# Flamingo block on one core: reordered queries, feature splits and stream mixing on VectorE, one block for feed-forward and queries, exponential in PSUM

**Profiler page.** How to read it: one execution, slowest core, us unless ns; L and a number is a source line. 1 busy time by engine, 2 the same in 40 slices (tenths; PEclk the granted TensorE clock), 3 DMA queues, 4 the chain that set the end, 5 groups by cost and what they waited for, 6 DMA issues and landing times. The chain is left out here.

```text
span 1733.8 us, 26874 instructions
## 1 busy us (share of the span) xinstructions
PE 1565.1 (90%) x9112; PEld 1397.7 (81%) x9112; DVE 1194.1 (69%) x2756; ACT 873.6 (50%) x1785; POOL 484.9 (28%) x632
## 2 busy tenths in 40 slices
PE   4979999999999999999999999999749888589798
PEld 3979889889889989888988988977637688577597
DVE  7348668658758758887887887887369968426611
ACT  3223844754664673474474475367236534436532
POOL 3231102102102101101110211762057556256442
PEclk9989999999999999999999999999879988689999
DMA  6746022012011111012112212221564171123140
GB/s 208 172 110 166 21 61 57 17 53 69 17 48 51 35 52 51 23 42 56 40 25 56 57 31 52 76 87 36 197 169 138 55 238 46 44 93 114 55 133 29
DMA packets 120741, 133.35 MB, mean 77 GB/s; under 512 B 40562, under 2 KB 97010, under 8 KB 119298
## 3 DMA queue, kind: packets, MB, share of 16 engines
q1 hardware_dynamic: 120466, 131.68, 26.1%
q10 hardware_dynamic: 144, 0.00, 0.0%
HBM read 107.64 MB, written 26.00 MB: 77 GB/s over the span
## 5 line engine op out<-in xcount | busy, mean ns | idle before, releaser
L151 POOL TENSOR_TENSOR keep_c_lo<-keep_raw,keep_c_hi 128x256 fp32r<-128x256 f32 (+1 forms) x192 | 150.8, 815 | 812.5 <-ACT keep_c_hi L811 535.3
L1010 DVE TENSOR_TENSOR a_p_lo<-a_p,a_p_hi 128x400 fp32r<-128x400 f32 (+1 forms) x416 | 262.3, 637 | 113.4 <-ACT a_p_hi L826 110.2
L895 DVE TENSOR_REDUCE a_max<-a_ps 100x2 f32<-100x512 f32 (+1 forms) x448 | 259.3, 614 | 31.2 <-PE a_ps L1138 26.0
L821 ACT ACTIVATE a_p<-a_ps 128x400 f32<-128x400 f32 (+1 forms) x416 | 207.0, 498 | 69.3 <-PE a_ps L32 34.8
L826 ACT ACTIVATE a_p_hi<-a_p 128x400 fp32r<-128x400 f32 (+1 forms) x416 | 223.9, 538 | 27.0 <-PE a_ps L32 0.7
L775 ACT ACTIVATE a_k_hi<-a_ps 96x256 fp32r<-96x256 f32 (+3 forms) x288 | 109.4, 380 | 163.6 <-PE a_ps L32 160.1
L1138 PE MATMUL a_ps<-a_k_hi,a_q_hi 96*100 96x256 f32 (+1 forms) x768 | 167.7, 288 | 9.9 <-DVE a_max L895 6.8
L30 PE MATMUL a_ps<-keep_c_hi,keep_wkv 128*128 128x256 f32 (+1 forms) x576 | 167.6, 291 | 8.9 <-PEq L309 8.8
L1418 POOL TENSOR_TENSOR t_c_lo<-t_feats,t_c_hi 128x256 fp32r<-128x256 f32 (+1 forms) x184 | 122.9, 708 | 182.8 <-ACT t_c_hi L1411 86.2
L886 DVE TENSOR_TENSOR a_k_lo<-a_ps,a_k_hi 96x256 fp32r<-96x256 f32 (+3 forms) x288 | 121.5, 422 | 71.5 <-ACT a_k_hi L775 65.5
L775 ACT ACTIVATE a_v_hi<-a_ps 128x384 fp32r<-128x384 f32 (+1 forms) x104 | 51.0, 491 | 227.5 <-PE a_ps L32 227.5
(11 more groups left out here) (295 smaller groups left out, 3662.4 us busy)
## 6 DMA issues: line engine op xcount, KB each, us to landing
keep_raw<-in_ctxT SPq DMA_DIRECT2D x40, 512.0 KB, 4.1
t_feats<-in_ctxT SPq DMA_DIRECT2D x16, 1024.0 KB, 5.5
t_feats<-in_ctxT SPq DMA_DIRECT2D x8, 840.0 KB, 6.6
t_feats<-in_wgT SPq DMA_DIRECT2D x20, 256.0 KB, 3.6
t_feats<-in_wuT SPq DMA_DIRECT2D x20, 256.0 KB, 3.9
t_feats<-in_wdT SPq DMA_DIRECT2D x20, 256.0 KB, 4.5
a_scale<-recip_scratch SPq DMA_DIRECT2D x32, 150.0 KB, 2.7
q_hi_scratch<-q_q_hi SPq DMA_DIRECT2D x24, 150.0 KB, 2.5
```

Source lines behind the costliest of these rows:

```text
L151: last = nc.gpsimd.tensor_tensor(keep["c_lo"][:, slot, k, 0:n], keep["raw"][:, k, 0:n], keep["c_hi"][:, slot, k, 0:n].bitcast(F32), ALU.su ...
L821: nc.scalar.activation(p[0:n, g % 2, :], ps[0:n, S0 + g % 3, 0:G * T], ACT.Exp, scale=scale).then_inc(exp_done, 1)
L895: nc.vector.tensor_reduce(maxima[:, heads[0]:heads[-1] + 1, c], ps[0:T, S0 + n % 3, 0:len(heads) * CHUNKS[c][1]].rearrange("p (h k) -> p h ...
L1010: nc.vector.tensor_tensor(p_lo[0:n, s % RING, :], p[0:n, s % 2, :], p_hi[0:n, s % RING, :].bitcast(F32), ALU.subtract).then_inc(p_lo_ready, 1)
```

**Old kernel.**

| what | before |
|---|---|
| median of three runs | 1740.59 us (1736.7 to 1741.36) |
| the profiled execution | 1735.57 us, span 1733.8 us |
| busy: TensorE, VectorE, ScalarE, GpSimd | 1565.1, 1194.1, 873.6, 484.9 us |
| 20 to 100 us (queries): TensorE busy of 80 us, clock | 59.56 us, 0.92 |
| 1250 to 1295 us (start of the late stages): TensorE busy of 45 us, clock | 16.24 us, 0.65 |
| 1395 to 1485 us (first feed-forward half): TensorE, VectorE busy of 90 us, clock | 75.44, 68.71 us, 0.90 |
| 1485 to 1535 us (queries of the second half): TensorE busy of 50 us, clock | 36.52 us, 0.68 |

**Computes.**

```python
# x: 8 batches x 100 rows x 512; ctx: 8 x 1444 x 512
x = x + tanh(g_xattn[0]) * L0_xattn(layernorm(x), ctx)  # 16 heads, 4 KV heads of 96; keys are ctx and x
x = x + tanh(g_ffn[0])   * L0_ffn(layernorm(x))         # four streams of 128, mixed by 4x4 Sinkhorn matrices
x = x + tanh(g_xattn[1]) * L1_xattn(layernorm(x), ctx)  # one head of 512, values are ctx
x = x + tanh(g_ffn[1])   * L1_ffn(layernorm(x))         # (silu(x Wg) * (x Wu)) Wd, inner size 1376

# in L0_ffn:
H_res = (1 - g) * I + g * sinkhorn(logits)              # per row, 50 iterations
x_mixed = einsum('btij,btjc->btic', H_res, x_streams)
y_distributed = einsum('btc,btn->btnc', y, H_post)
return x_mixed + y_distributed
```

**Patch.** The query groups run first over the first half of the rows with two weight blocks; the turned rows are rounded by ScalarE and split by VectorE straight from PSUM, and the second half is turned after the third group. The query scratch is laid out head by head, so that a store writes runs of four batches where it wrote runs of one, and a load of one batch reads shorter runs. The exponential of the first attention is written back to its PSUM bank, four such banks are in rotation, and both of its consumers read PSUM. At the start of the late stages VectorE splits all three chunks of batch 0's features, GpSimd starts with batch 1 and waits for the stream rows only after it, and the loads are reordered. VectorE alone mixes the four batches, in 80 scalar_tensor_tensor operations, with up to 18 side steps after a chunk of the feed-forward instead of 12. The block of queries becomes the tail of the feed-forward's block (its code moves unchanged into methods, with other PSUM banks).

```diff
-Q_GROUPS = [(kv, j, half) for kv in range(WB) for half in range(2) for j in range(QP)]
+Q_GROUPS = [(kv, j, half) for kvs in ((0, 1), (2,), (3,)) for half in range(2) for kv in kvs for j in range(QP)]
+TURN_AFTER, WQ_LO_AT, WQ_HI_AT, CHUNKS_AT, CHUNK1_LOAD = 2, {6: 2, 12: 3}, {3: 2, 6: 3}, {6: 0, 14: 1}, 8
+TURN_BANKS = (0, 1, 6, 7)
...
-                        sp.dma_start(to[:, batches, kv * G + j, :], rows[0:HD]).then_inc(q_stored[slot], 16)
+                        sp.dma_start(to[:, kv * G + j, batches, :], rows[0:HD]).then_inc(q_stored[slot], 16)
...
+                round_block(0)
+                round_latents(range(B // 2))
+                round_block(1)
+                keep_latents(range(B // 2))
+                root(1)
+                for i in range(NQ):
+                    round_queries(i)
+                    if i == TURN_AFTER:
+                        round_latents(range(B // 2, B))
+                        keep_latents(range(B // 2, B))
...
-                        dve.wait_ge(xnT_ready, b + 1)
-                        nc.vector.tensor_copy(xnT_hi[:, :, cols], xnT[:, :, cols]).then_inc(xnT_hi_ready, 1)
                         dve.wait_ge(xnT_hi_ready, b + 1)
-                        nc.vector.tensor_tensor(xnT_lo[:, :, cols], xnT[:, :, cols], xnT_hi[:, :, cols].bitcast(F32),
-                                                ALU.subtract).then_inc(xnT_lo_ready, 1)
...
+                        nc.vector.tensor_tensor(xnT_lo[:, :, cols], ps[:, TURN_BANKS[b % 4], 0:NK * T].rearrange("p (k t) -> p k t", t=T),
+                                                xnT_hi[:, :, cols].bitcast(F32), ALU.subtract).then_inc(xnT_lo_ready, 1)
...
-                    pe.wait_ge(xnT_lo_ready, (half + 1) * (B // 2) if kv == 0 else B)
-                    pe.wait_ge(wq_lo_ready[kv % 2], kv // 2 + 1)
+                    pe.wait_ge(xnT_lo_ready, (half + 1) * (B // 2))
+                    pe.wait_ge(wq_lo_ready[kv // 2], kv % 2 + 1)
...
-                        act.wait_ge(p_lo_ready, STEPS * b + max(g - 1, 0))
-                        nc.scalar.activation(p[0:n, g % 2, :], ps[0:n, S0 + g % 3, 0:G * T], ACT.Exp,
-                                             scale=scale).then_inc(exp_done, 1)
+                        bank = ps[0:n, S0 + g % S_BANKS, 0:G * T]
+                        nc.scalar.activation(bank, bank, ACT.Exp, scale=scale).then_inc(exp_done, 1)
...
-                        nc.scalar.activation(p_hi[0:n, g % RING, :], p[0:n, g % 2, :], ACT.Copy).then_inc(p_hi_ready, 1)
+                        nc.scalar.activation(p_hi[0:n, g % RING, :], bank, ACT.Copy).then_inc(p_hi_ready, 1)
...
-                        nc.vector.tensor_tensor(p_lo[0:n, s % RING, :], p[0:n, s % 2, :],
+                        nc.vector.tensor_tensor(p_lo[0:n, s % RING, :], ps[0:n, S0 + s % S_BANKS, 0:G * T],
...
-                    pe.wait_ge(exp_done, STEPS * b + max(g - 2, 0))
+                    pe.wait_ge(p_lo_ready, STEPS * b + max(g - S_BANKS + 1, 0))
...
-SIDE_EARLY, SIDE_MORE, SIDE_FEED = 12, (1, 7, 8, 11), 12
+SIDE_START = 6
+SIDE_EARLY, SIDE_MORE, SIDE_FEED = 12, (1, 7, 8, 11), 18
...
-            if i == HB - 1:
-                dve.wait_ge(self.y_done, POOL_OPS)
-            else:
-                while self.chunk < MIX_CHUNKS[i]:
-                    dve = yield True
-                for j in range(STREAMS):
-                    dve.wait_ge(self.terms_ready, STREAMS * (STREAMS * i + j + 1))
-                    dve.wait_ge(self.side_done, side)
-                    nc.vector.tensor_tensor(streams, streams, self.terms[j], ALU.add).then_inc(self.side_done, 1)
+            for j in range(STREAMS + 1):
+                of = self.xn[0:T, i, j * SW:(j + 1) * SW].bitcast(F32) if j < STREAMS else self.y[:, i, :]
+                for r in range(STREAMS):
+                    by = self.h_res[:, i, r, j:j + 1] if j < STREAMS else keep["h_pp"][:, HB + i, 1, r:r + 1]
+                    if j:
+                        dve.wait_ge(self.side_done, side - STREAMS + 1)
+                    nc.vector.scalar_tensor_tensor(out=streams[:, r, :], in0=of, scalar=by, in1=streams[:, r, :],
+                                                   op0=ALU.mult, op1=ALU.add).then_inc(self.side_done, 1)
...
-            if half == 0 and f in MIX_CHUNKS:
-                self.scalar_terms(act, MIX_CHUNKS.index(f))
-            if half == 0 and f == MIX_CHUNKS[-1]:
+            if half == 0 and f == NFC - 1:
                 self.root_of(act, slice(0, HB), HB + 1)
...
+                t.load_features(sp, first + 1, 0)
+                load_rows(0, slice(0, HB))
+                for c in range(1, NSB):
                     t.load_features(sp, first + 1, c)
+                load_rows(1, slice(HB, B))
...
-                pool.wait_ge(t.c_ready, 1)
-                t.split_features(pool, nc.gpsimd, first, 1)
-                t.split_features(pool, nc.gpsimd, first, 2)
-                pool.wait_ge(t.rows_in[1], 48)
+                pool.wait_ge(t.c_ready, NSB)
                 for b in batches[1:]:
                     t.pool_features(pool, b)
+                    if b == first + 1:
+                        pool.wait_ge(t.rows_in[1], 48)
...
-                t.beside(dve, SIDE_EARLY)
+                for c in range(1, NSB):
+                    t.beside(dve, SIDE_START)
+                    t.split_features(dve, nc.vector, first, c)
...
-                t.pool_mixing(pool, HB - 1)
+                t.pool_queries(pool)
...
+                t.vector_queries(dve)
...
-        query_half(t)
...
-        q_hi, q_lo = (dram(n, [HD, B, H, T]) for n in ("q_hi_scratch", "q_lo_scratch"))
+        q_hi, q_lo = (dram(n, [HD, H, B, T]) for n in ("q_hi_scratch", "q_lo_scratch"))
```

More of the change, by code:

```diff
@@ L335, in _ @@
                         rows = q[:, slot, :].bitcast(F32).rearrange("d (b t) -> d b t", t=T)
-                        sp.dma_start(to[:, batches, kv * G + j, :], rows[0:HD]).then_inc(q_stored[slot], 16)
-                        sp.dma_start(to[32 * j:32 * (j + 1), batches, kv * G + G - 1, :], rows[HD:128]).then_inc(q_stored[slot], 16)
+                        sp.dma_start(to[:, kv * G + j, batches, :], rows[0:HD]).then_inc(q_stored[slot], 16)
+                        sp.dma_start(to[32 * j:32 * (j + 1), kv * G + G - 1, batches, :], rows[HD:128]).then_inc(q_stored[slot], 16)
                 sp.wait_ge(small_loaded, 16)
@@ L348, in _ @@
                                         fill=1.0, base=0, pattern=[[-1, 128]], channel_multiplier=1).then_inc(ident_ready, 1)
-                for j in (0, 2):
+                for j in (0, 1):
                     pool.wait_ge(wq_hi_ready, j + 1)
                     for of, to in packed_pieces(j):
-                        last = nc.gpsimd.tensor_tensor(to(wq_lo), of(wq), to(wq_hi).bitcast(F32), ALU.subtract)
+                        for k in range(NK):
+                            last = nc.gpsimd.tensor_tensor(to(wq_lo)[:, k], of(wq)[:, k], to(wq_hi)[:, k].bitcast(F32), ALU.subtract)
                     last.then_inc(wq_lo_ready[0], 1)
@@ L375, in round_block, with turned_rows, round_latents, keep_latents @@
                     last.then_inc(wq_hi_ready, 1)
[L377 to L392, removed]
+                def turned_rows(b):
+                    return ps[:, TURN_BANKS[b % 4], 0:NK * T].rearrange("p (k t) -> p k t", t=T)
+                def round_latents(batches):
+                    for b in batches:
+                        act.wait_ge(turned, b + 1)
+                        nc.scalar.activation(xnT_hi[:, :, b * T:(b + 1) * T], turned_rows(b), ACT.Copy).then_inc(xnT_hi_ready, 1)
+                def keep_latents(batches):
+                    for b in batches:
+                        act.wait_ge(xnT_lo_ready, b + 1)
+                        nc.scalar.activation(xnT[:, :, b * T:(b + 1) * T], turned_rows(b), ACT.Copy).then_inc(xnT_ready, 1)
+                def round_queries(i):
                     act.wait_ge(q_done, i + 1)
@@ L396, in _ @@
                     nc.scalar.activation(q_hi[:, i % QR, :], ps[:, 2 + i % 4, 0:HALF], ACT.Copy).then_inc(q_hi_ready, 1)
+                round_block(0)
[8 more added lines that the diff above has]
+                        keep_latents(range(B // 2, B))
+                    if i in WQ_HI_AT:
+                        round_block(WQ_HI_AT[i])
+                    if i == NQ // 2:
+                        act.wait_ge(small_loaded, 16)
+                        nc.scalar.activation(keep["tanh"][:, 0:4], keep["gates"][:, 0:4], ACT.Tanh).then_inc(gate_ready, 1)
+                        nc.scalar.activation(keep["gates"][:, 5:6], keep["gates"][:, 4:5], ACT.Exp, scale=-1.0).then_inc(gate_ready, 1)
             @block.vector
@@ L410, in split_latents, with normalise_rows @@
                         cols = slice(b * T, (b + 1) * T)
-                        dve.wait_ge(xnT_ready, b + 1)
-                        nc.vector.tensor_copy(xnT_hi[:, :, cols], xnT[:, :, cols]).then_inc(xnT_hi_ready, 1)
```

(131 more changed lines are left out.)

120 lines of the change are left out of this document (12 added, 108 removed).

**Effect.** The kernel now needs 2.8% less time.

The changed kernel takes 1690.68 us (median of four runs, 1688.8 to 1693.62) where the kernel before took 1738.64 us (median of four): a ratio of 0.9721, 95% interval 0.9707 to 0.9736. The profiled execution took 1690.17 us, its span is 1688.4 us. The forecast was minus 34 us; between the two profiled executions the last matmul moved by 45.7 us.

The account below looks back on a forecast made before the run. The prediction took TensorE to bound the kernel over most of the span, so only its waits could pay. Its terms, minus 11, 2, 10, 4 and 7 us, sum to minus 34 us: 1706 us, range 1690 to 1727.

Parts of the forecast that it names:

- Query stage: Query stage: starting on half the rows and longer store runs take 13 us off, a slower first load costs 2: minus 11 us.
- slower first load of queries: Query stage: the first load of queries was taken to be slower by 2 us, set against 13 us of gains.
- Longer runs in the stores should drain the rest sooner: End of query stage: longer store runs should shorten TensorE's 8.8 us wait for what its block still stores; no separate size.
- First attention: First attention: TensorE hardly waits, and the new wait asks nothing that weighing the values did not need already: minus 2 us.
- Start of the late stages: Start of the late stages: the 11.3 us wait for GpSimd's split comes from rows GpSimd waits for before batch 1: minus 10 us.
- First feed-forward half: First feed-forward half: VectorE mixes in 80 operations at 450 ns, needs about 86 us and nearly bounds the stretch: minus 4 us.
- The strongest rival: First feed-forward half: 80 operations at 1010 ns lose about 40 us, outweighing gains of about 25: 1755 us; slower given 0.07.
- Joining the blocks: Border after the first feed-forward half: joining two blocks saves their 4.2 us wait and some low clock: minus 7 us.

**Why the prediction was right, and what it got wrong.**

The kernel became faster by 48 us (1738.64 to 1690.68 us, ratio 0.9721, interval 0.9707 to 0.9736) because TensorE, which bounds it, stands still less in five places: 15.4 us in the query stage, 10.8 us at the start of the late stages, 9.5 us in the first attention, 6.1 us at the border of the first feed-forward half and the next queries, and 3.3 us in that half. The forecast was 1706 us, within 1690 to 1727: the direction and four of the five places were right. The sum, 34 us, was 12 us short of the 45.7 us in the traces, nearly all of it in the query stage and the first attention, so that the measured time lies at the very edge of the range.

- **Query stage, forecast 11 us, measured 15.4: the size was off, and the reason only in part right.** The forecast credited the order of the groups, which starts on half of the rows, with removing the 9.3 us wait for their low parts. With the old order alone put back that wait was 3.0 us, the kernel took 1692.4 us, 1.7 us more, and the first attention started 0.3 us later. What sets the end of the stage is SyncE's stream of 96 stores, 477 ns each. By the traces it starts 7.1 us earlier and is 7.7 us shorter, 14.8 of the 15.4 us.
  - It starts at 32.86 us instead of 39.95 us, because VectorE needs 4.1 us for the turned rows instead of 13.9 us. Of those 13.9 us, 6.4 were lost beside GpSimd, where one split took 3.67 us instead of 0.57 us; split from PSUM the rows lose nothing beside it. This was read from the traces and not put back alone.
  - It has no hole. With the second context chunk loaded and rounded late again the kernel took 1698.37 us, 7.7 us more, SyncE stood from 58.76 to 63.47 us, and the first attention started 3.8 us later. The forecast had seen only the 3.6 us that TensorE waited for a query at the end of that hole, not VectorE's 9.8 us behind the load.
  - Its issues are shorter. With the old scratch layout the kernel took 1695.84 us, 5.2 us more, at 521 ns an issue.
  - The 2 us set aside for a slower first load of queries came to 0.4 us (2.2 against 1.8 us).
- **"Longer runs in the stores should drain the rest sooner" failed as a reading of the end of the stage.** TensorE waited 8.8 us there before and 9.1 us after. Its queries end earlier, but the stream of issues sets the end; the layout pays in that stream (with the old layout the wait is 11.7 us).
- **First attention, forecast 2 us, measured 9.5: this is the step that failed.** The forecast read that TensorE hardly waits over the whole stretch, and that no new wait appears. It did not see that VectorE was held up by GpSimd: the split of the exponentials read both inputs from SBUF, and the 76 of 416 that ran beside GpSimd's work took 928 ns on average where the others took 572 ns. With one input in PSUM all take 570 ns.
  - With the exponential in SBUF again the kernel took 1705.78 us and its first attention was 13.4 us longer. With only the wait for a free buffer put back, in which ScalarE then stood for 20.0 us (33.4 us before), it took 1690.18 us, no difference: being free of that wait is worth nothing by itself.
  - Half of the 27 us that VectorE's splits lost was in batch 7, where GpSimd mixes streams: there VectorE made its 42 instructions in 34.25 of 40 us and TensorE 170 matmuls; after, 52 in 27.25 us and 211. The changed kernel gains 10.3 us in that batch but keeps 4.1, because VectorE then stands 5.8 us for a load of reciprocals. The other 5.5 us were gained in batches 4 to 6, where TensorE waited 4.0 us for the split before and 1.6 us after; about 1.5 us go with the granted clock.
  - ScalarE's rounding from PSUM is also shorter (504 against 538 ns). Its share was not run apart, but with the exponential in SBUF again, and the rounding at 538 ns, batches 0 to 3 lose nothing.
- **Start of the late stages, forecast 10 us, measured 10.8: the cause was right, the size partly by luck.** GpSimd's split of batch 1 waited for rows that it did not need. With that wait alone put back the kernel took 1697.91 us, 7.2 us more, 6.3 of them in this stretch. Two things were not forecast. 4.5 us of the 11.3 came back as a wait for VectorE, which was busy for 20.4 of 22 us there with splits and Sinkhorn steps. And the granted clock stood at 0.50 for 6.8 us (from 1253.6 us), where before it had for 17.1 us (from 1278.5 us).
- **First feed-forward half, forecast 4 us, measured 3.3: right, by the traces alone.** The 80 mixing operations took 30.1 us of VectorE, where 36 us were estimated, and VectorE was busy for 77.5 of 95 us, where 86 us were estimated. TensorE still waits for it, 12.5 us in nine pieces instead of 17.0 us in three. The 3.3 us are what two larger terms leave: over the first nine of its 11 chunks of weights the changed kernel loses 13.8 us, and it gains 17.1 us in the rest, where TensorE had waited 10.3 us at once. The strongest rival, 1010 ns for each of the operations, did not come: those were measured while GpSimd mixed, and that work is gone.
- **Joining the blocks, forecast 7 us, measured 6.1 at the border and 0.5 behind it: right, by the traces alone.** From the turning of the output to that of the next rows it takes 1.8 us instead of 7.9 us; the 4.2 us wait between the blocks is gone, and the granted clock was 0.50 there before (1495 to 1503 us).

**What to carry to other kernels.**

When an operation of VectorE has a median of 575 ns and a longest of 1661 ns, look at what GpSimd does beside the long ones; keeping one of its two inputs in PSUM took away the whole tail, at no cost to ScalarE. The same loss stood in the query stage, where a split took 3.67 us instead of 0.57 us beside GpSimd, and a kernel has to be searched for it stage by stage. Read waits by the stage or batch, not over a stretch of a thousand us, and follow a short wait of TensorE back through the engines in front of it: 3.6 us on its list were the end of a hole that 9.8 us of another engine's wait had made. Where one queue issues all stores, count its issues: 96 of them at half a microsecond are the length of the stage, and what starts them, or makes them stand, moves its end.

**What had not been expected of the hardware.**

- A split of 128 x 400 with both inputs in SBUF took up to 1661 ns beside GpSimd in the first attention, and 3.67 us in the query stage beside one GpSimd operation of 3.42 us. With one input in PSUM it never took more than 577 ns in the first attention. GpSimd's own split of 128 x 256 in the first attention went from 819 to 744 ns in the mean at the same time, and took 818 ns with the exponential in SBUF again.
- The exponential written in place, from a PSUM bank to the same bank, took 488 ns where it took 498 ns into SBUF.
- The time SyncE needs to issue a store depends on the length of its runs: 477 ns in the mean with runs of 1600 bytes, 521 ns with runs of 400 bytes, for the same bytes.
